# A decoder layer: thirteen uses of two shared PSUM banks a batch become eight wide ones, and row copies and a scaling move to GpSimd

**Trace summary.** One profiled execution on the slowest core, in us unless ns is written; L12 is line 12 of the kernel. 1 busy time (PEld: TensorE's weight loads), 2 busy tenths in 40 slices (PEclk: granted clock), 3 DMA queues, 4 the chain that ended last, 5 costly groups with the idle time before them and its releaser, 6 DMA issues.

```text
span 4254.3 us, 151824 instructions
## 1 busy us (share of the span) xinstructions
PE 3803.0 (89%) x50434; PEld 3093.0 (73%) x50434; DVE 3413.8 (80%) x10793; ACT 3471.5 (82%) x11373; POOL 2208.2 (52%) x1882
## 2 busy tenths in 40 slices
PE   4888888888888888888559999999999999999986
PEld 3566666666666666665348988888988888898875
DVE  4777777777777777778658888888888888888888
ACT  4888888888888888989638888888888888888876
POOL 1344444444444444444556666666666666666632
PEclk8999999999999999999789999999999999999998
DMA  1222222222222222222154444444444444444434
GB/s 52 74 67 68 76 67 70 74 67 72 71 67 77 69 68 76 67 68 74 55 174 152 147 144 150 148 142 148 150 144 148 150 144 147 149 145 146 126 102 157
DMA packets 544665, 455.97 MB, mean 107 GB/s; under 512 B 45696, under 2 KB 535936, under 8 KB 544256
## 3 DMA queue, kind: packets, MB, share of 16 engines
q1 hardware_dynamic: 544256, 450.28, 34.5%
HBM read 391.38 MB, written 33.55 MB: 100 GB/s over the span
## 4 chain that ended last, share of the span: by engine, by line
PE 57%; ACT 18%; issue 10%; DVE 9%; POOL 2%; ACTq 2%; DVEq 1%; DMA 1%; SPq 1%; POOLq 0%
PE bank_score_b L695 15%; ACT arena L797 8%; PE bank_score_a L708 7%; PE bank_turn L722 7%; PE bank_score_s L747 7%; ACT arena L806 4%; PE bank_value L594 3%; PE bank_score_b L690 3%; PE bank_turn L505 2%; PE bank_score_s L538 2%; PE bank_turn L734 2%; PE bank_turn L514 2%; PE bank_score_a L555 2%; ACT arena L815 2%; ACT arena L785 1%
## 5 line engine op out<-in xcount | busy, mean ns | idle before, releaser
L695 PE MATMUL bank_score_b<-arena 128*128 128x256 f16 x6144 | 822.3, 274 | 0.0
L797 ACT ACTIVATE arena<-arena 128x128 f32<-128x128 f32 x2048 | 798.8, 409 | 1.8 <-DVE arena L1067 1.5
L1459 POOL TENSOR_TENSOR arena<-arena 128x512 f32<-128x512 f32 x256 | 266.4, 1041 | 803.9 <-DVE arena L1101 803.6
L695 PEld LDWEIGHTS bank_score_b<-arena 128*128 128x128 f16 x6144 | 601.8, 98 | 76.1 <-DVE arena L1356 6.9
L1043 DVE TENSOR_TENSOR arena<-bank_turn,arena 128x256 f16<-128x256 f32 (+3 forms) x704 | 331.7, 493 | 220.4 <-ACT arena L785 220.0
L929 ACT ACTIVATE arena<-bank_score_b 128x512 f16<-128x512 f32 x512 | 300.9, 588 | 248.7 <-PE bank_score_b L695 244.8
L785 ACT ACTIVATE arena<-bank_turn 128x256 f16<-128x256 f32 (+3 forms) x704 | 303.8, 444 | 220.2 <-PE bank_turn L505 122.6
L1525 POOL TENSOR_TENSOR arena<-arena 128x512 f32<-128x512 f32 x192 | 244.7, 1274 | 420.8 <-ACT arena L965 420.8
L1339 DVE TENSOR_TENSOR arena<-bank_score_b,arena 128x512 f16<-128x512 f32 x512 | 352.4, 688 | 136.3 <-ACT arena L929 132.6
L708 PE MATMUL bank_score_a<-arena 128*128 128x128 f16 x6144 | 430.0, 220 | 4.6 <-POOL arena L1528 3.2
L1528 POOL TENSOR_TENSOR arena<-arena 128x512 f16<-128x512 f32 x256 | 299.1, 1168 | 252.1 <-ACT arena L970 252.1
(11 more groups left out here) (140 smaller groups left out, 11589.3 us busy)
## 6 DMA issues: line engine op xcount, KB each, us to landing
arena<-scratch_x2T SPq DMA_DIRECT2D x256, 512.0 KB, 4.7
arena<-scratch_x_parts SPq DMA_DIRECT2D x256, 512.0 KB, 3.9
arena<-in_mask_dram SPq DMA_DIRECT2D x256, 256.0 KB, 2.9
arena<-arena SPq DMA_DIRECT2D x1536, 16.0 KB, 1.8
arena<-in_x_dram SPq DMA_DIRECT2D x128, 128.0 KB, 2.8
arena<-in_w_ffn_dram SPq DMA_DIRECT2D x64, 256.0 KB, 4.2
arena<-in_ctx_dram SPq DMA_DIRECT2D x64, 128.0 KB, 2.6
scratch_x<-arena SPq DMA_DIRECT2D x64, 128.0 KB, 1.8
```

What stands on the lines that cost most here:

```text
L695: last = mm(dst, f_slT[:, y % 2, a, k, x_].rearrange("p b s -> p (b s)"), f_w[:, slot, p, k, x_, :], start=False, stop=k == DT - 1 and i == 2)
L797: last = nc.scalar.activation(c_prob[:, r, :], c_prob[:, r, :], ACT.Exp, bias=c_negmax[:, r:r + 1], scale=-1.0, accum_out=one(c_sum[:, st. ...
```

**Starting point.**

| | before |
|---|---|
| median of three runs | 4249.01 us (4247.5 to 4249.63) |
| the profiled execution, its own time | 4256.21 us |
| span of the profiled execution | 4254.3 us |
| mean granted TensorE clock | 0.952 |
| PE / PEld busy | 3803.0 / 3093.0 us (89% / 73%) |
| DVE busy | 3413.8 us (80%) |
| ACT busy | 3471.5 us (82%) |
| POOL busy | 2208.2 us (52%) |

**Task.**

```python
def reference(x, ctx, mask, ...):                       # x, ctx: 64 x 128 x 256
    x = layernorm(x + self_attn(x))
    x = layernorm(x + cross_attn(x, ctx, ctx, mask))
    return layernorm(x + soft_moe(x))

def self_attn(x):                                       # 16 heads; row 0, column 0 and |i-j| <= 32 are seen
    q, k, v = x @ Wq.T, x @ Wk.T, x @ Wv.T
    return softmax(where(seen, q k^T * 0.25, -inf)) v @ Wo.T

def cross_attn(query, key, value, mask):                # two score maps a head
    s1, s2 = q1 k1^T * 0.25 + mask, q2 k2^T * 0.25 + mask
    out = (softmax(s1) - lam * softmax(s2)) v
    return (out / sqrt(mean(out * out, per head) + 1e-5) * rms_scale * 0.2) @ W_o
```

**Modification.** The thirteen uses become eight, each filling a whole bank of 512 columns where a self and a cross use of 256 can be put side by side: the two inputs, the two values, the two outputs, the two output projections and the two normed rows. They are written two to a quarter, in a fixed order. The layer-norm statistics of the two parts are kept in two-column tiles, so that their small instructions are shared. The copies of the normed rows `x1` (into a ring) and `x2` (its high part) go from ScalarE to GpSimd, as a multiplication by one, and the RMS scaling of the cross output goes from VectorE to GpSimd. The RMS root moves from the end of a GpSimd step to its start. ScalarE runs one more trailing step. The loop order of `x2T` in memory changes with its store and its load.

```diff
-        TURN = [("s_oT", "s_tail"), ("c_oT", "c_tail"), ("s_qk", "s_proj"),
-                ("s_wo", "s_tail"), ("c_wo", "c_tail"), ("c_q", "c_proj"),
-                ("c_k", "c_proj"), ("s_v", "s_proj"), ("c_v", "c_proj"),
-                ("s_xT", "s_pre"), ("c_cT", "c_pre"), ("x1T", "s_tail"), ("x2T", "c_tail")]
+        TURN = [("s_qk", "s_proj"), ("oT", "tail"), ("c_k", "c_proj"), ("wo", "tail"),
+                ("c_q", "c_proj"), ("xT", "pre"), ("v", "proj"), ("nT", "tail")]
 # TensorE: one step
                 first_scores(0)
                 turn_normed(st.last())
                 slot_start(0)
-                turn("s_oT", s_o)
+                project_T("s_qk", SQ, s_xT)
                 cross_scores(0, 1)
                 values(0)
                 first_scores(1)
-                turn("c_oT", c_o)
-                project_T("s_qk", SQ, s_xT)
+                turn_outputs()
                 slot_start(1)
-                project("s_wo", SO, s_oT)
+                project_T("c_k", CK, c_cT)
                 cross_scores(1, 1)
                 values(1)
                 first_scores(2)
-                project("c_wo", CO, c_oT)
-                project_T("c_q", CQ, c_xT)
+                project_outputs()
                 slot_start(2)
-                project_T("c_k", CK, c_cT)
+                project_T("c_q", CQ, c_xT)
                 cross_scores(2, 1)
                 values(2)
                 first_scores(3)
-                project("s_v", SV, s_xT)
-                project("c_v", CV, c_cT)
+                turn_inputs()
                 slot_start(3)
+                project_values()
                 cross_scores(3, 1)
-                turn("s_xT", s_in)
-                turn("c_cT", c_in)
                 values(3)
 # ScalarE: one step
                 slot_start(0)
-                hi_turn("s_oT", ...)
+                normed_hi(st.last())
                 cross_exps(0, 1)
-                hi_turn("c_oT", ...)
                 hi_turn("s_qk", ...)
                 slot_start(1)
-                squares("s", ...)
+                hi_pair("oT", oT, "tail")
                 cross_exps(1, 1)
-                hi_turn("c_q", ...)
+                hi_turn("c_k", ...)
                 slot_start(2)
-                squares("c", ...)
-                hi_turn("c_k", ...)
+                squares()
                 cross_exps(2, 1)
-                hi_turn("s_v", ...)
-                hi_turn("c_v", ...)
-                prob_hi("c", 3)
-                self_exps(3)
-                hi_turn("s_xT", ...)
-                hi_turn("c_cT", ...)
-                prob_hi("s", 3)
-                cross_exps(3, 0)
-                nc.scalar.activation(x1_ring[...], x1, ACT.Copy).then_inc(sig["x1_kept"], 1)
+                hi_turn("c_q", ...)
+                slot_start(3)
+                hi_pair("xT", xT, "pre")
                 cross_exps(3, 1)
-                nc.scalar.activation(x2_parts[:, HI, :], x2, ACT.Copy).then_inc(sig["x2_hi"], 1)
-                hi_turn("x1T", ...)
-                hi_turn("x2T", ...)
+                hi_turn("v", ...)
 # VectorE: one step
                 slot_start(0)
-                turned_normed(st.last())
+                lo_values(st.last())
                 slot_middle(0)
-                lo_T("s_oT", s_oT)
-                nc.vector.tensor_tensor(in3(c_o, H), in3(c_oraw, H), spread(c_rms, DH), ALU.mult).then_inc(sig["c_o"], 1)
+                lo_pair("nT", nT, "tail", st.last())
                 slot_start(1)
-                lo_T("c_oT", c_oT)
                 lo_q("s_qk", s_qk, "s_proj")
                 slot_middle(1)
-                norm_mean("s", ...)
+                lo_pair("oT", oT, "tail")
                 slot_start(2)
-                norm_mean("c", ...)
-                lo_q("c_q", c_q, "c_proj")
-                norm_variance("s", ...)
+                lo_turn("c_k", ...)
+                norm_means()
                 slot_middle(2)
-                lo_T("c_k", c_k)
-                norm_apply("s", ...)
-                norm_variance("c", ...)
+                norm_variances()
                 ...
                 slot_start(3)
-                lo_v("s_v", s_v, "s_proj")
-                lo_v("c_v", c_v, "c_proj")
-                slot_middle(3, turned_inputs)
+                lo_q("c_q", c_q, "c_proj")
+                norm_applies()
+                slot_middle(3)
+                lo_pair("xT", xT, "pre")
                 ...
-                norm_apply("c", ...)
 # GpSimd: one step
+                reciprocal_root("c_rms", "c_ms", b, c_rms, c_ms)
+                pool.tensor_tensor(in3(c_o, H), in3(c_oraw, H), spread(c_rms, DH), ALU.mult).then_inc(sig["c_o"], 1)
                 blend_unit(0)
                 blend_unit(1)
-                reciprocal_root("s_rstd", "s_veps", ...)
                 blend_unit(2)
-                reciprocal_root("c_rstd", "c_veps", ...)
+                reciprocal_root("rstd", "veps", st.b("tail"), n_rstd2[:, both], n_veps2[:, both])
                 pool.tensor_tensor(c_sq, c_oraw, c_oraw, ALU.mult).then_inc(sig["c_sq"], 1)
+                pool.tensor_tensor(x1_ring[...], x1, one_col.broadcast_to([P, D]), ALU.mult).then_inc(sig["x1_kept"], 1)
+                pool.tensor_tensor(x2_parts[:, HI, :], x2, one_col.broadcast_to([P, D]), ALU.mult).then_inc(sig["x2_hi"], 1)
+                pool.tensor_tensor(x2_parts[:, LO, :], x2, x2_parts[:, HI, :], ALU.subtract).then_inc(sig["x2_parts"], 1)
                 blend_unit(3)
-                pool.tensor_tensor(x2_parts[:, LO, :], x2, x2_parts[:, HI, :], ALU.subtract).then_inc(sig["x2_parts"], 1)
-                reciprocal_root("c_rms", "c_ms", ...)
```

More of the change, by code:

```diff
@@ L120, in decoder_layer @@
         LAG = {"s_pre": 0, "s_proj": 1, "s_core": 2, "s_late": 3, "s_tail": 4,
-               "c_pre": 4, "c_proj": 5, "c_core": 6, "c_late": 7, "c_tail": 8}
+               "c_pre": 4, "c_proj": 5, "c_core": 6, "c_late": 7, "c_tail": 8,
+               "pre": 0, "proj": 1, "tail": 4}
+        LIVE = {part: B + (4 if part in ("pre", "proj", "tail") else 0) for part in LAG}
         STEPS = B + max(LAG.values())
@@ L162, in on @@
             def on(self, part):
-                return not self.known or 0 <= self.b(part) < B
+                return not self.known or 0 <= self.b(part) < LIVE[part]
             def b(self, part):
@@ L190, in count @@
                 if self.known:
-                    before = sum(min(max(self.b(p), 0), B) for p in parts)
+                    before = sum(min(max(self.b(p), 0), LIVE[p]) for p in parts)
                     return before + self.slot(order, use) + 1
@@ L206, in made, with both @@
                 return (self if same else self.last()).count(order, use)
+            def both(self, part, size=1):
+                first = 0 if self.on(f"s_{part}") else 1
+                last = 2 if self.on(f"c_{part}") else 1
+                return slice(first * size, last * size)
             def last(self):
@@ L381, in body @@
                     if later(b):
[L382 removed]
+                        sp.wait_ge(sig["turn_written"], st.last().count("turn", "xT"))
                     sp.dma_start(s_in, batch(x, b)).then_inc(sig["s_in"], DMA)
@@ L395, in body @@
                 if st.last().on("c_tail"):
-                    sp.wait_ge(sig["turn_read"], st.last().count("turn", "x2T"))
-                    sp.dma_start(batch(scratch_x2T, st.last().b("c_tail")), x2T.rearrange("p a k s -> p (a k s)")).then_inc(sig["x2T_stored"], DMA)
+                    sp.wait_ge(sig["turn_read"], st.last().count("turn", "nT"))
+                    sp.dma_start(batch(scratch_x2T, st.last().b("c_tail")), x2T.rearrange("p k a s -> p (k a s)")).then_inc(sig["x2T_stored"], DMA)
                 if st.on("s_proj"):
@@ L408, in body @@
                 load_mask(st, 2)
+                if st.on("c_tail"):
+                    b = st.b("c_tail")
+                    sp.wait_ge(sig["x2"], b + 1)
+                    sp.dma_start(batch(scratch_x2, b), x2).then_inc(sig["x2_stored"], DMA)
                 if st.on("c_proj"):
@@ L500, in turn_bank, with turn @@
                     return bank[f"turn{[u for u, _ in TURN].index(use) % 2}"]
-                def turn(use, src, step=st):
-                    dst = turn_bank(use, step)
+                def turn(dst, which, src):
                     for k in range(DT):
-                        last = nc.tensor.transpose(dst[:, k * P:(k + 1) * P], src[:, k * P:(k + 1) * P], ident[:, :])
-                    last.then_inc(sig["turn_written"], 1)
+                        at = which * D + k * P
+                        last = nc.tensor.transpose(dst[:, at:at + P], src[:, k * P:(k + 1) * P], ident[:, :])
+                    return last
                 def project_T(use, col, src):
@@ L516, in project_T, with project @@
                     last.then_inc(sig["turn_written"], 1)
-                def project(use, col, src):
-                    dst = turn_bank(use)
```

(153 more changed lines are left out.)

171 lines of the change are left out of this document (54 added, 117 removed).

**Estimate beforehand.** The prediction took TensorE's 27.9 us of a 31.6 us batch as the floor. Waits shrinking about 2.0 us a batch over 64 batches would save 128 us, giving 4121 us, range 4040 to 4215 us.

**Effect.** The edit cost 3.5% of the run time.

| | before | after |
|---|---|---|
| median | 4248.56 us (4 runs) | 4393.85 us (4391.84 to 4402.44, 4 runs) |
| ratio | | 1.0347, 95% interval 1.0331 to 1.0362 |
| profiled execution: span | 4254.3 us | 4400.6 us |
| mean granted TensorE clock, whole kernel | 0.952 | 0.917 |
| one batch in the full attention loop | 31.6 us | 34.1 us |

The kernel became 145 us slower, 3.5%. The batch lengths are the time between the same instruction of successive batches. The windows view of 900 to 1200 us answers to the earlier trace rows; the columns are the same.

What follows compares the result with a forecast made beforehand.

Steps and rivals of the forecast that it cites:

- The wide uses stand a quarter of a batch apart per bank: Shared banks TensorE fills: this spacing of wide uses should leave each bank time to be read before its next use.
- its 27.9 us is the floor: TensorE in the attention loop: busy 88% of a 31.6 us batch, work unchanged, so at most 3.7 us can return.
- two thirds of the 2.9 us: TensorE's waits per batch for shared banks and the scaled cross output: expected to shrink by about 2.0 us, not vanish.
- 128 us were forecast: Attention loop: the gain from shorter waits, about 2.0 us a batch times 64 batches.
- The terms of work: ScalarE loses 1.5 us a batch (evictions 4.87 to 4.18 us, two 0.41 us copies); GpSimd receives about 1.9 us.
- The 0.92 us that the scaling took on VectorE: VectorE: the scaling of the cross output, 0.92 us a batch, was to leave for GpSimd.
- The way to a slower kernel that was named: GpSimd copies before the last blend delay TensorE's probabilities: 1.9 us uncovered against 1.5 gained, near 4275 us; slower 0.11.

**Why the prediction was wrong.**

The main cause of the slower kernel is TensorE's granted clock. The change made a gap in TensorE's work in quarter 3, 1.11 us for GpSimd's blend and 2.08 us for a bank, and behind it the clock fell to half, for about 9.9 us of a batch, against about 4.4 us before the change. With nothing moved and the 2.08 us filled with nine useless products, the kernel took 4258.08 us in place of 4393.85 us, and the batch 31.44 us in place of 34.1 us. So the fall cost the changed kernel 136 us, nearly the size of the 145 us lost. It lies in the attention stage: from the first batch to the last, at one VectorE instruction of each batch, the profiled executions took 2114.2 - 169.1 = 1945.1 us before, 2253.8 - 164.5 = 2089.3 us after, and 2119.1 - 165.4 = 1953.7 us with the gap filled. The 136 us are not a share of the 145 us, since the kernel before has a half-clock stretch of its own, whose price no run gives. The forecast had no term for the clock at all.

The Trainium skill, TensorE: Matmul & The Clock Gate, Part 1: The HAM clock gate, says that the half rate is the default, that activity releases it, and that the rate is set by how busy TensorE has recently been. The traces agree: 0.50 behind the 2.08 us of idleness, 1.00 throughout where that time was filled.

**"The wide uses stand a quarter of a batch apart per bank, which should leave each bank time to be read before its next use."** This is the step that failed. The distance was counted on TensorE's list alone. The value product needs the bank of the query use; VectorE reads that use only in quarter 3, behind its maxima and the first mask, and the product waited 2.08 us a batch for it. In VectorE's timeline of the kernel after, the maxima (L1106) and the read of the query use (L1082), whose end at 1042.53 us lets the product start at 1042.58 us:

```profile
1040.40 0.68 DVE L1106 TENSOR_REDUCE arena<-bank_score_s 128x4 f32<-128x512 f32 x1
...
1041.84 0.69 DVE L1082 TENSOR_TENSOR arena<-bank_turn,arena 128x512 f32 x1
```

**Why VectorE was late there.** On VectorE the forecast counted only work that leaves. The shared variance instruction waited 0.71 us for both squares of ScalarE and then lasted 1.18 us, where its ancestor took 0.14 us. VectorE's and GpSimd's timelines of the kernel after show beside what:

```profile
1003.94 1.26 POOL L1493 TENSOR_TENSOR arena<-arena 128x512 f32<-128x512 f32 x1
1004.05 1.18 DVE L1181 TENSOR_SCALAR arena<-arena 128x2 f32<-128x2 f32 x1 [0.71 <-ACT arena L845]
```

The variance starts 0.11 us behind the blend pass on GpSimd and ends 0.03 us behind it, at 1005.23 us against 1005.20 us. The Trainium skill, SBUF — State Buffer, section SBUF: two separate sides, states that VectorE and GpSimd share a port pair: of a GpSimd instruction and a VectorE instruction in a 2-port mode, or with two inputs in SBUF, the one that starts first holds it to its end while the other blocks. The two ends agree with that; that the variance, with one input, ran in such a mode is not shown. With the variance moved behind the two output scalings of its quarter, the bank's wait fell to 0.97 us and the kernel took 4202.15 us. The 0.71 us wait for the squares was gone there; the instruction met another blend pass and still lasted 0.85 us.

**"TensorE keeps its matmuls and transposes, so its 27.9 us is the floor."** Wrong: those 27.9 us were busy time at a mean clock of 0.93, which stood in the row that the forecast read. With the clock held at 1.00 and the same matmuls, by moving the value product behind the second scores, TensorE was busy 245 of 300 us, 25.0 us of a 30.6 us batch. Busy time taken at a varying clock is no floor.

**"I expect waits to shrink by two thirds of the 2.9 us."** ScalarE's wait for the shared banks did shrink, from 2.9 to 0.7 us a batch. The batch did not follow, since a new wait grew: VectorE waited 7.2 us a batch for the second cross scores, 1.3 us before. The change put a wide use between the turned probabilities and the second scores in each quarter, on the loop that runs over VectorE's blend factors and GpSimd's blend to the next turned probabilities. With all four of these uses behind the scores the kernel took 4078.86 us, with the value product alone moved 4194.80 us, both at a clock of 1.00 in the loop; in the order of the change, with the gap filled and the same clock, it took 4258.08 us. So the order kept back some 179 us beside what the clock took. The gain with the order mended is 170 us on the kernel before, where 128 us were forecast, but it has the help of the full clock, which the forecast did not count.

**The terms of work** on ScalarE and GpSimd were sized well: the evictions came to 4.19 us a batch where 4.18 were forecast, and the passes on GpSimd to 0.61 to 0.62 us each where 0.62 were. The 0.92 us that the scaling took on VectorE did not show: VectorE was busy 24.9 us a batch before (236.75 of 300 us) and after (219.25 of 300 us). With the scaling back on VectorE, at another place in its list, it lasted 0.42 us, so the row that the forecast read was not the price of the work alone.

**The way to a slower kernel that was named**, GpSimd's copies ahead of its last blend, was not the one that came. With copies and scaling moved back and the blend put first, the kernel took 4321.94 us, and that gain came with batches that kept the clock: at full clock its batch lasted 31.63 us, against 31.44 us with the passes on GpSimd and the gap filled.

What stays open: why, with the passes moved back, the same 2.09 us of idleness let the clock fall in some batches and not in others. How much of the time of the kernel before is its own half-clock stretch was not tried, and its trace does not tell: no batch of it from 600 to 1800 us kept the full clock, each has 3.4 to 6.4 us at half.

**What to carry to other kernels.**

Read the granted clock of the stage before taking a busy share for a floor, and ask of every reordering whether it lengthens TensorE's gaps: here two gaps of 1.1 and 2.1 us, close together, cost 2.7 us a batch more than their own length. When uses of a shared bank are reordered, count the distance on the engine that frees the bank, not on the one that fills it. Work that is not on the loop between engines belongs behind the instruction that feeds the loop; moving it there was worth 315 us here, the clock included.

**What the runs showed of the hardware.**

- Useless work made the kernel faster: nine more products of 512 columns a batch, 2.10 us, took 136 us off.
- The same value product took 1.48 us at a granted clock of 1.00 and 2.74 us at 0.50; the second scores 0.81 and 1.49 us.
- A VectorE instruction on two numbers a row (L1181) took 1.18 us beside a GpSimd pass, and another of the same form (L1173) 0.17 us with no pass beside it; one on 16 numbers a row (L1246), whose ancestor took 0.16 us, took 0.94 us beside a pass.
